# Issuing two of the first batch's four groups of stacking transfers from ScalarE's queue

### What does this kernel compute?

```python
def layer0(x, emb):                       # x (8, 256, 512), emb (8, 1, 512)
    scale, shift = split(emb @ W_emb + b_emb)
    xn = rms_norm(x, g_norm) * (1 + scale) + shift
    q, k, v = heads(xn @ W_qkv)           # 16 heads of 32
    q, k = rms_norm(q, g_q), rms_norm(k, g_k)
    attn = softmax(q @ k.T * 32 ** -0.5)
    o = merge(attn @ v)
    return o + o @ W_out
x = x + layer0(x, cond)
x = x + layer1(x, cond)                   # one masked head of width 16 over 512 features, then Wo
```

### What was edited?

At slot -9 of ScalarE's program, for groups 1 and 3 of the first batch, ScalarE waits for the split of the heads and issues the group's 12 transfers; SP leaves these two groups out for that batch. Groups 0 and 2 of the first batch and all groups of the seven others stay with SP. The transfers and their semaphores are the same.

```diff
--- before.py
+++ after.py
@@ -38,6 +38,7 @@
 V_OUT = (-15, 2, 2)
 HEADS = (-13, 1, NG)
 STACK = (-12, 4, NG)
+FIRST_STACKS, BY_SCALAR = -10, (1, 3)
 MAX = (-8, 1, H)
 SHIFT = (-4, 4, NG)
 LOGITS = (0, 1, H)
@@ -306,7 +307,8 @@
                 for l, _k in due(s, *MASK_LOAD):
                     load_mask(l)
                 for f, g in due(s, *STACK):
-                    stack_rows(f, g)
+                    if f > 0 or g not in BY_SCALAR:
+                        stack_rows(f, g)
             for k in range(2):
                 sp.wait_ge(s_out[k], 16 * (B // 2))
 
@@ -545,6 +547,14 @@
                 act.wait_ge(v_k1lo, at(l, 1, 1))
                 a.activation(sums1, ps_c[0:4 * DK, :], ACT.Copy).then_inc(a_sums, 1)
 
+            def first_stack_rows(g):
+                act.wait_ge(v_headlo, g + 1)
+                for k in range(G):
+                    rows = slice(k * HD, (k + 1) * HD)
+                    for block_, parts in enumerate((slice(1, 3), slice(1, 4, 2), slice(0, 3, 2))):
+                        act.dma_start(f32(qk_stack[block_ * HD:(block_ + 1) * HD, :, G * g + k, :]),
+                                      f32(heads_T[g][rows, parts, :])).then_inc(s_stack[g], 16)
+
             for s in range(FIRST, LAST):
                 if s == FIRST_WEIGHTS:
                     weights_hi(0)
@@ -552,6 +562,9 @@
                 if s == LAST_WEIGHTS:
                     weights_hi(2)
                     weights_hi(3)
+                if s - 1 == FIRST_STACKS:
+                    for g in BY_SCALAR:
+                        first_stack_rows(g)
                 if s == WOUT_HI:
                     wout_hi_part()
                 for b, h in due(s, *LOGITS):
```

### What did one profiled run look like?

One profiled execution on the slowest core, in us unless ns is written; L12 is line 12 of the kernel. 1 busy time (PEld: TensorE's weight loads), 2 busy tenths in 40 slices (PEclk: granted clock), 3 DMA queues, 4 the chain that ended last, 5 costly groups with the idle time before them and its releaser, 6 DMA issues.

```text
span 591.0 us, 8952 instructions
## 1 busy us (share of the span) xinstructions
PE 466.9 (79%) x2877; PEld 328.3 (56%) x2877; DVE 332.3 (56%) x577; ACT 282.6 (48%) x606; POOL 149.6 (25%) x315
## 2 busy tenths in 40 slices
PE   5395965979988988897889888987897678867663
PEld 1283754658666746684568566855675355544231
DVE  0742557444467836675576746584767366555334
ACT  3465444445476516662665456634753453362230
POOL 2585321342233233222233123320321000100000
PEclk9698979889999989998999879999999778968756
DMA  8903223225322332233324232323232323200100
GB/s 322 216 2 105 68 71 97 55 56 153 74 50 58 114 78 73 59 117 75 86 55 127 71 91 55 91 66 95 56 83 74 94 55 90 66 25 1 53 0 35
DMA packets 42325, 47.49 MB, mean 80 GB/s; under 512 B 8212, under 2 KB 33568, under 8 KB 42280
## 3 DMA queue, kind: packets, MB, share of 16 engines
q1 hardware_dynamic: 42280, 46.93, 29.1%
HBM read 17.41 MB, written 4.19 MB: 37 GB/s over the span
## 4 chain that ended last, share of the span: by engine, by line
PE 47%; DVE 15%; SPq 14%; ACT 9%; issue 8%; DMA 4%; POOL 1%; DVEq 0%; ACTq 0%
SPq L266 13%; PE ps_a L821 11%; PE ps_o L905 10%; PE ps_b L821 7%; DVE head_T L728 4%; DMA qk_stack<-heads_T 4%; PE ps_max L877 3%; PE ps_d L915 3%; PE ps_logit L891 3%; PE ps_d L936 2%; DVE maxima L663 2%; PE ps_c L930 2%; DVE e_lo L721 1%; ACT e_hi L540 1%; PE ps_c L947 1%
## 5 line engine op out<-in xcount | busy, mean ns | idle before, releaser
L496 ACT ACTIVATE e<-ps_logit 128x512 f32<-128x512 f32 x128 | 76.1, 594 | 172.3 <-PE ps_logit L891 172.1
L663 DVE TENSOR_REDUCE maxima<-ps_max 128x2 f32<-128x512 f32 x128 | 87.8, 687 | 113.6 <-PE ps_max L877 113.3
L877 PE MATMUL ps_max<-qk_stack 96*128 96x256 f32 x256 | 56.1, 302 | 37.9 <-DMA qk_stack<-heads_T 37.9
L877 PEld LDWEIGHTS ps_max<-qk_stack 96*128 96x128 f32 x256 | 49.0, 199 | 53.6 <-issue 37.5
L891 PE MATMUL ps_logit<-qk_stack 97*128 97x256 f32 x256 | 58.6, 312 | 2.0 <-ACT e L496 1.9
L391 POOL TENSOR_TENSOR o_lo<-o_n,o_hi 128x256 fp32r<-128x256 f32 x32 | 23.4, 732 | 130.3 <-ACT o_hi L510 130.3
L821 PE MATMUL ps_a<-wqkv_hi,xn_hi 128*128 128x512 f32 x96 | 44.1, 459 | 6.9 <-POOL xn_lo L369 6.9
L380 POOL TENSOR_TENSOR head_t<-head_y 128x16 f32<-128x16 f32 x32 | 10.7, 335 | 141.1 <-ACT head_y L480 140.7
L891 PEld LDWEIGHTS ps_logit<-qk_stack 97*128 97x128 f32 x256 | 42.6, 204 | 4.5 <-ACT e L496 3.0
L721 DVE TENSOR_TENSOR e_lo<-ps_d,e_hi 128x512 fp32r<-128x512 f32 x32 | 22.1, 690 | 37.6 <-ACT e_hi L540 37.5
L905 PE MATMUL ps_o<-e,v_all 128*32 128x256 f32 x512 | 42.0, 455 | 0.0
(11 more groups left out here) (139 smaller groups left out, 993.2 us busy)
## 6 DMA issues: line engine op xcount, KB each, us to landing
qk_stack<-heads_T SPq DMA_DIRECT2D x384, 64.0 KB, 2.0
x_in<-in_x_dram SPq DMA_DIRECT2D x8, 512.0 KB, 4.4
x<-in_x_dram SPq DMA_DIRECT2D x8, 512.0 KB, 3.5
out_dram<-x SPq DMA_DIRECT2D x8, 512.0 KB, 3.0
w_qkv_in<-in_L_cond_W_qkv_dram SPq DMA_DIRECT2D x4, 768.0 KB, 10.7
w_emb_in<-in_L_cond_W_emb_dram SPq DMA_DIRECT2D x4, 512.0 KB, 6.2
mask_bc<-in_cond_dram SPq DMA_DIRECT2D x8, 256.0 KB, 3.2
w_out_in<-in_L_cond_W_out_dram SPq DMA_DIRECT2D x1, 1024.0 KB, 18.6
```

The lines of the kernel that those rows point to most:

```text
L496: a.activation(e[h % (2 * G)][:].rearrange("p t n -> p (t n)"), ps_logit[:], ACT.Exp).then_inc(a_e, 1)
L663: v.tensor_reduce(maxima[:, h // G, :, h % G], ps_max[h % 2][:].rearrange("p (t n) -> p t n", t=NT), AX.X, ALU.max).then_inc(v_max, 1)
L877: ins = mm(ps_max[h % 2][:, t * N:(t + 1) * N], q_stack[0:SHIFT_ROW, h, t * P:(t + 1) * P], k_stack[0:SHIFT_ROW, h, :], start=True, stop=True)
```

### How fast was the old version?

| what | value |
|---|---|
| time, median of 3 runs | 594.3 us |
| the profiled execution's own time | 592.83 us |
| its span | 591.0 us |
| mean granted TensorE clock | 0.898 |
| busy: TensorE, VectorE, ScalarE, GpSimd | 79%, 56%, 48%, 25% of the span |
| chain that ended last: TensorE, VectorE, SP's queue, ScalarE | 47%, 15%, 14%, 9% |
| stacking transfers | 384 of 64 KB, 2.0 us from issue to landing |

### What was predicted before the run?

The prediction took the kernel around the change as bound by a chain alternating between TensorE and SP's queue. It added TensorE's 6.0 us wait: 594.3 + 6.0 = 600.3 us, range 594.0 to 605.5.

### Faster or slower?

The kernel now needs 0.71% more time.

The changed kernel took 599.71 us (median of 20 runs, 595.64 to 605.40), the kernel before 594.64 us beside it (20 runs, 592.06 to 599.38). The ratio is 1.0071, 95% interval 1.0047 to 1.0095: slower by 0.71%, or 4.2 us (594.64 x 0.0071). The ratio compares fast runs only and leaves out two slow ones of the changed kernel, 604.82 and 605.40 us, so it is not the quotient of the two medians.

A forecast was written before the change was run, and what follows sets the result against it.

The forecast's parts named there:

- The path: First batch: ScalarE's 24 issues delay copy-out, bank, TensorE's third product, maxima transpose, shift and group 2's landing by 6.0 us.
- group 1's move: SP's queue, first batch: taking group 1 off a queue that was idle afterwards gives nothing.
- An issue costs ScalarE what it costs SP, 0.64 us: ScalarE's 24 added issues: estimated from SP's rows at 0.64 us each, 15.4 us.
- begin at about 51.2: ScalarE's 24 issues, first batch: they start when the heads are split, at about 51.2 us.
- end at 66.6: ScalarE's 24 issues, first batch: finished at 66.6 us, the 3.1 us of work behind them at 69.7.
- ends at 70.3: ScalarE's copy-out of batch 1's first q product, 0.60 us at 60.55 before, now finishes at 70.3 us.
- stand still for 6.0 us: TensorE at batch 1's third product, begun at 64.28 before: waits 6.0 us for the bank of the first q product.
- move by the same 6.0 us: SP's shift of group 0 at 67.01 and group 2's landing at 77.6 each come 6.0 us later.
- At most 1 us: Group 3 stacked some 20 us earlier gains at most 1 us, as group 2's shift hangs on VectorE's maxima.
- I see no slack that takes it back: Behind the first batch's delay, later work follows in slot order, so the 6.0 us stays to the end.
- slower by over 1%: Whole kernel's time: the outcome class given the highest chance, 0.54, against 0.42 for within 1%.
- well under 0.25 us: ScalarE's issue time if not slower: all 24 fit its 5.99 us idle before the copy-out, giving 593.8 us.

The follow-up runs named there:

- second trace: The changed kernel itself, run again unmodified for another profile and a comparison with the kernel before: 600.06 us, ratio 1.0129 (1.0094 to 1.0163).
- first comparison: The changed kernel (groups 1 and 3 on ScalarE) against the kernel before, 20 runs each: 599.71 against 594.64 us, ratio 1.0071.
- the second: The changed kernel run again, unmodified, against the kernel before at 593.29 us (11 runs): 600.06 us, ratio 1.0129 (1.0094 to 1.0163).
- the other five kernels: Against the kernel before: 24 copies on ScalarE, 605.14 us; group 1 alone, 596.73; group 3 alone, 596.27; 24 issues in portions, 593.89; group 1 and 12 copies, 602.62.

### Why was the prediction right, and which terms were mis-sized?

The main cause of the slower time: 24 transfers issued in one piece hold ScalarE for 15 us, a copy out of PSUM behind them goes from 60.55 to 70.05 us, and TensorE stands 5.17 us waiting for that bank (4.63 us in a second trace). Three measurements carry it. With all transfers back on SP and ScalarE held by copies instead, the stall was 5.27 us and the kernel 1.37% slower (0.88 to 1.86). With 12 of the 24 issues on ScalarE, group 1's or group 3's, there was no stall and no measurable loss (ratios 1.0013 and 1.0007). With all 24 there but 12 of them in portions of three, the ratio was 0.9973 (0.9936 to 1.0009).

- *The path.* The prediction took group 1's move as worth nothing, since SP's queue was idle afterwards, and the loss as running over the copy-out, the bank, the transpose of the maxima and the shift (SP's copy of a group's negated maxima into the stack) to group 2's landing. The traces show each of these late, in that order, and the move of group 1 alone left the time where it was (1.0013).
- *An issue costs ScalarE what it costs SP, 0.64 us.* Measured 0.648 us. The Trainium skill, page "DMA: Bandwidth & Descriptors", section "Issuing engines are not separate DMA queues", says that DMAs started on several engines share the same DMA engines, and that starting them on several at once saves only the time to initiate them, "which is usually small relative to the DMA itself". That the engines are shared no run here shows; landing took 2.0 to 2.1 us from either queue. On the cost of initiating, the traces differ: twelve initiations take 7.7 us where the last transfer lands 2.0 us behind.
- *The issues "begin at about 51.2" and "end at 66.6", the copy-out "ends at 70.3".* They began at 51.4 and ended at 67.0, and the copy-out was done at 70.6. TensorE was to stand still for 6.0 us ahead of batch 1's third product. That product started 6.40 us later than before, but the wait was 5.17 us, as TensorE itself came to it 1.08 us later (its last matmul ahead of it at 65.12 instead of 64.04).
- *The shift of group 0 and group 2's landing "move by the same 6.0 us"* is the step that was mis-sized. The shift moved by 7.97 us, in a second trace by 7.80. Behind the stall TensorE's clock was 0.50 of full speed, and the way from the product to the shift took 1.57 us longer (1.40 in the second trace); the prediction had no term for that. The Trainium skill, page "TensorE: Matmul & The Clock Gate", section "Part 1: The HAM clock gate", describes that clock as set by how busy TensorE has recently been. The trace agrees: 1.00 over this product in the kernel before, 0.50 behind the 5.17 us stall.
- *"At most 1 us" for group 3's early landing.* At the third shift, which the prediction spoke of, it made no difference: 7.79 us late with group 3 back on SP and ScalarE held as long, by group 1's issues and 12 copies, 7.75 and 7.95 in the changed kernel. The fourth shift was 8.97 us late instead of 7.24 and 7.44, but one issue of SP that took 0.77 us longer than the others is part of that, and by the twentieth shift nothing of it was left (7.59 against 7.87 and 9.21). In time, 602.62 against 600.06 us, the two can't be told apart. So the term stays unsettled around 1 us.
- *"I see no slack that takes it back."* A little was taken back: by the eighth shift the lags of 7.97 and 7.80 us were 7.29 and 7.10, and with group 3 alone on ScalarE a lag of 1.79 us had shrunk to 0.21.
- *The time.* 599.71 us against 600.3, inside 594.0 to 605.5. That the two lie 0.6 us apart is partly luck. The increase, forecast at 6.0 us, was 4.2 us (2.8 to 5.6) in the first comparison and 7.7 us (5.6 to 9.7) in the second, on either side of the forecast. The class held likeliest, slower by over 1%, was missed in the first, 0.71%, whose interval ends at 0.95%; in the second it was 1.29%, with an interval from 0.94%. The two intervals meet just under 1%, and these runs don't say on which side the truth lies.
- *ScalarE issuing in "well under 0.25 us"*, the way to a time not slower, didn't occur. What that case rested on, that nothing is lost where the copy-out isn't held up, was borne out: with a block of 7.9 us ahead of the copy-out and the rest in portions, the time was that of before.

What stays open: in both traces of the changed kernel the stacking begins 1.2 us later than before (49.14 and 49.15 against 47.96), ahead of any moved transfer. In the other five kernels it began 0.3 to 0.8 us later than before. ScalarE's issues then also began late, at 51.36 where they began at 50.62 with group 1 alone, so up to 0.7 us of the lag may come from there. No run tells whether that is the programs' different layout or the one early execution of before.

### What carries over to other kernels?

Price transfers given to a second engine as that engine's own time, number times issue, and compare the unbroken block with the slack of the first thing behind it that another engine waits for. Here 7.9 us went in unseen and 15.7 us stalled TensorE. Where the slack is short, spread the issues through the engine's own order. And ask what the queue that is relieved would have done with the time: SP was idle behind group 1, so relieving it gained nothing.

### What did the runs show of the hardware?

- ScalarE and SP issuing at once hardly slowed each other: SP's first twelve issues took 7.78 to 7.91 us in the five traces with ScalarE issuing group 1 beside them, 7.72 us (half of the 24) in the kernel before.
- In four traces a stall of TensorE of 4.6 to 5.3 us cost 1.4 to 1.6 us more on the way to the next shift, as matmuls behind it started 0.43 us apart instead of 0.23.
- One trace is a poor measure of a small difference. With group 1 alone on ScalarE the shifts lagged 0.32 us behind those of the kernel before at 201 us and 2.83 us at 247, with no transfer of the change near, and yet no difference in time could be measured. In the stretch between, the granted clock was 0.84 instead of 0.94, first the kernel before and then the other:

```profile
201.00:232.00 31.00, 24.84 (x137) 16.73 (x139) 17.46 (x32) 13.85 (x34) 5.47 (x15) 0.94 0.28 77
```

```profile
201.00:234.00 33.00, 27.05 (x130) 18.05 (x130) 17.69 (x32) 14.02 (x33) 5.31 (x14) 0.84 0.27 73
```
